# The end of the head-size-8 attention stage written out step by step, with other banks and fewer unread products

**Profiler page.** One profiled execution on the slowest core, in us unless ns is written; L12 is line 12 of the kernel. 1 busy time (PEld: TensorE's weight loads), 2 busy tenths in 40 slices (PEclk: granted clock), 3 DMA queues, 4 the chain that ended last, 5 costly groups with the idle time before them and its releaser, 6 DMA issues. The chain is left out here.

```text
span 3522.1 us, 96791 instructions
## 1 busy us (share of the span) xinstructions
PE 3457.5 (98%) x39199; PEld 3077.1 (87%) x39199; DVE 2319.1 (66%) x3902; ACT 2104.8 (60%) x5278; POOL 1290.1 (37%) x1278
## 2 busy tenths in 40 slices
PE   8999999999999999999999999899999999999999
PEld 6777778787888899999999999889999999998888
DVE  5788866665455567676776676656666666667454
ACT  4777777776334666566566556566666666665343
POOL 5333333332343243333333333433333333334332
PEclk9999999999999999999999999999999999999999
DMA  4444433321100100000000000000000000000000
GB/s 105 114 107 109 98 87 84 89 76 54 46 0 0 37 2 2 2 1 1 2 1 2 1 2 2 23 7 5 3 5 3 5 3 5 3 3 1 20 22 23
DMA packets 99756, 101.68 MB, mean 29 GB/s; under 512 B 31249, under 2 KB 74129, under 8 KB 99345
## 3 DMA queue, kind: packets, MB, share of 16 engines
q1 hardware_dynamic: 93408, 94.41, 10.6%
q0 software_dynamic: 5120, 1.35, 0.2%
q10 hardware_dynamic: 816, 0.08, 0.0%
HBM read 20.76 MB, written 5.24 MB: 7 GB/s over the span
## 5 line engine op out<-in xcount | busy, mean ns | idle before, releaser
L1217 POOL TENSOR_TENSOR a_probs<-a_probs,a_rsums 128x1024 f32<-128x1024 f32 x160 | 303.5, 1897 | 710.8 <-DVE a_rsums L1346 708.7
L1249 ACT ACTIVATE a_probs<-a_scores_banks,a_negmax 128x128 f32<-128x128 f32 x1280 | 371.4, 386 | 197.5 <-DVE a_negmax L1325 197.5
L1666 POOL TENSOR_TENSOR c_probs<-c_probs,c_rsums 128x616 f32<-128x616 f32 x160 | 233.9, 1462 | 618.1 <-DVE c_rsums L1795 618.1
L731 ACT ACTIVATE s_probs<-s_scoresT_banks 128x1024 f32<-128x1024 f32 (+1 forms) x320 | 327.1, 1022 | 182.7 <-PE s_scoresT_banks L908 180.4
L817 DVE TENSOR_REDUCE s_negmax<-s_scores_banks 128x8 f32<-128x1024 f32 (+1 forms) x320 | 322.2, 1007 | 134.3 <-PE s_scores_banks L890 130.9
L1703 ACT ACTIVATE c_probs<-c_scores_banks,c_negmax 128x77 f32<-128x77 f32 x1280 | 311.6, 334 | 133.9 <-DVE c_negmax L1783 133.1
L1354 DVE COPY a_probsT<-a_scores_banks 128x1024 f32<-128x1024 f32 x160 | 195.6, 1223 | 170.0 <-PE a_scores_banks L1422 169.9
L1783 DVE TENSOR_REDUCE c_negmax<-c_scores_banks 128x4 f32<-128x308 f32 x320 | 138.2, 473 | 238.8 <-PE c_scores_banks L1874 195.3
L2169 DVE SCALAR_TENSOR_TENSOR f_hidden<-f_value_bank,bias,f_gate 128x512 f32<-128x512 f32 x160 | 120.1, 750 | 246.8 <-ACT f_gate L2144 244.8
L686 POOL DMA_DIRECT2D s_q_stack<-s_shift x160 | 93.6, 585 | 488.9 <-ACT s_shift L754 482.5
L2144 ACT ACTIVATE f_gate<-f_gate_bank,bias 128x512 f32<-128x512 f32 x160 | 109.9, 687 | 260.9 <-PE f_value_bank L332 260.8
(11 more groups left out here) (319 smaller groups left out, 10473.8 us busy)
## 6 DMA issues: line engine op xcount, KB each, us to landing
s_q_stack<-front SPq DMA_DIRECT2D x192, 160.0 KB, 3.3
s_k_stack<-front SPq DMA_DIRECT2D x96, 160.0 KB, 3.8
s_out<-s_heads SPq DMA_DIRECT2D x128, 80.0 KB, 2.5
s_k_stack<-front SPq DMA_DIRECT2D x96, 96.2 KB, 3.0
x_tokens<-in_x SPq DMA_DIRECT2D x16, 320.0 KB, 3.7
out_x<-x_tokens SPq DMA_DIRECT2D x16, 320.0 KB, 2.4
s_q_stack<-s_shift POOLq DMA_DIRECT2D x160, 8.0 KB, 2.5
s_ctx_in<-in_ctx SPq DMA_DIRECT2D x16, 115.5 KB
```

What stands on the lines that cost most here:

```text
L731: nc.scalar.activation(probs[i][0:NK, :, :], scoresT[0:NK, :, :], ACT.Exp).then_inc(s_exp, 1)
L1217: nc.gpsimd.tensor_tensor(probs[n % 4][:], probs[n % 4][:], rsums[n % 2][:].unsqueeze(2).broadcast_to([P, UNIT, TOK]), ALU.mult).then_inc( ...
L1249: last_one = nc.scalar.activation(probs[n % 4][:, h, :], scores[n % 2][:, h // GROUP, h % GROUP * TOK:(h % GROUP + 1) * TOK], ACT.Exp, bia ...
L1666: nc.gpsimd.tensor_tensor(probs[n % 5][:], probs[n % 5][:], rsums[n % 2][:].unsqueeze(2).broadcast_to([P, UNIT, NK]), ALU.mult).then_inc(s ...
```

**Starting point.**

| what | us |
|---|---|
| median of three runs | 3530.03 |
| lowest, highest run | 3522.09, 3530.37 |
| time of the profiled execution | 3525.25 |
| its span | 3522.1 |
| busy PE (TensorE products) | 3457.5 (98%) |
| busy PEld (TensorE weight loads) | 3077.1 (87%) |
| busy DVE (VectorE) | 2319.1 (66%) |
| busy ACT (ScalarE) | 2104.8 (60%) |
| busy POOL (GpSimd) | 1290.1 (37%) |

**Reference program.**

```python
def _attn(x, ctx, wq, wk, wv, wo, bo, heads):        # first block, heads of size 8
    ...
    sim = jnp.einsum('bhid,bhjd->bhij', q, k) * scale
    a = jax.nn.softmax(sim, axis=-1)
    out = jnp.einsum('bhij,bhjd->bhid', a, v)
    out = out.transpose(0, 2, 1, 3).reshape(b, n, heads * dh)
    return out @ wo + bo
h1 = _ln(x, n1_g, n1_b)
x = _attn(h1, h1, q1, k1, v1, o1_w, o1_b, heads) + x
h2 = _ln(x, n2_g, n2_b)
x = _attn(h2, context, q2, k2, v2, o2_w, o2_b, heads) + x
h3 = _ln(x, n3_g, n3_b)
proj = h3 @ ff_w1 + ff_b1
a, g = jnp.split(proj, 2, axis=-1)
ff = a * jax.nn.gelu(g, approximate=False) @ ff_w2 + ff_b2
return ff + x
```

**Patch.** The loop now ends at the last unit, and what its 20 further steps did is written out once for each engine. The last five transposed score tiles alternate between `scoresT` and `scores`. The second last quad's results use `max_bank`, `even_bank` and `odd_bank`, the last quad's the four single banks of `scores` and `scoresT`. Of the 80 unread products in those steps 17 are left (12 before the wait for the last reciprocals, 5 before the last output projection). In `hold` only its conditions are shortened. Two halves of the next stage's weights are prepared at other places.

```diff
--- before.py
+++ after.py
@@ -493,7 +493,8 @@
     BURST, BURST_QUADS = 12, (18, 23, 28)
     CONSTANTS, CONSTANTS_ALL = 8, 17
     START, START_KEEP = 10, 4
-    DRAIN_KEEP = 4
+    HOLD_KEEP = 4
+    GATHER_KEEP, SPREAD_KEEP = 12, 5
 
     with ExitStack() as ctx:
         sb = lambda name, shape, dt=F32: ctx.enter_context(nc.sbuf_tensor(f"{tag}_{name}", shape, dt))
@@ -571,9 +572,13 @@
 
         def run(engine, step, prepare=lambda k: None):
 
-            for k in range(-2 * QUNITS, (TOTAL + 2) * QUNITS):
+            for k in range(-2 * QUNITS, TOTAL * QUNITS):
                 step(k)
                 prepare(k + 2 * QUNITS)
+
+        BEHIND = range(LAST_UNIT - ST_LAG, LAST_UNIT)
+        LAST_ORDER = GROUPS * TOTAL - 1
+        drain_banks = lambda n: (scoresT, scores)[(n - BEHIND[0]) % 2]
 
         def projection_at(k):
 
@@ -670,6 +675,15 @@
             m.load_tokens(sp, 2)
             run(sp, step, prepare)
 
+            last = heads[(TOTAL - 1) % 2]
+            sp.wait_ge(s_heads, GROUPS * TOTAL)
+            sp.dma_start(sums[:], last[1:P:32, :, :]).then_inc(s_sums_in, 16)
+            sp.wait_ge(s_y, 2 * (TOTAL - 1))
+            for half in range(2):
+                for b in range(2):
+                    sp.dma_start(out[:, half, b * 2 * P:(b + 1) * 2 * P],
+                                 last[64 * b:64 * (b + 1):SPREAD, :, half * 2 * P:(half + 1) * 2 * P]).then_inc(s_out_in, 16)
+
         @block.gpsimd
         def _(pool):
             def step(k):
@@ -704,6 +718,10 @@
             m.constants(pool)
             ones(k_stack[0][:].bitcast(F32), 1.0)
             run(pool, step, prepare)
+
+            pool.wait_ge(s_shift, LAST_ORDER + 1)
+            pool.dma_start(q_stack[(TOTAL - 1) % 2][31:P:32, GROUPS - 1, :].bitcast(F32), shift[LAST_ORDER % 2][:].bitcast(F32))\
+                .then_inc(s_shift_in[LAST_ORDER % 2], 16)
 
         @block.scalar
         def _(act):
@@ -768,19 +786,38 @@
                     weights[0].wait_split(act)
                 if 0 <= u < len(weights[1].units):
                     weights[1].scalar_high(act, u)
-                u = k - (TOTAL + 2) * QUNITS + 2
-                if 0 <= u < len(following.units):
-                    if u == 0:
-                        for half in range(2):
-                            act.wait_ge(s_stack[half], 16 * STACK_DMAS * TOTAL)
-                    else:
-                        act.wait_ge(s_pv, QUNITS * (TOTAL - 1))
-                    following.scalar_high(act, u)
-                if k == (TOTAL + 2) * QUNITS + ST_LAG:
-                    nc.scalar.activation(m.scratch[:], m.eps[:, 0:1], first_gelu)
+                if k == (TOTAL + 2) * QUNITS - 2:
+                    for half in range(2):
+                        act.wait_ge(s_stack[half], 16 * STACK_DMAS * TOTAL)
+                    following.scalar_high(act, 0)
+
+            def drain_exp(n):
+                NK = keys_of(TOTAL - 1)
+                act.wait_ge(s_scoresT, n + 1)
+                act.wait_ge(s_pv, n - 1)
+                nc.scalar.activation(probs[n % 2][0:NK, :, :], drain_banks(n)[0:NK, :, :], ACT.Exp).then_inc(s_exp, 1)
+
+            def drain_heads(g):
+                act.wait_ge(s_pv, LAST_UNIT - 2 * (GROUPS - 1 - g))
+                nc.scalar.copy(heads[(TOTAL - 1) % 2][:, g, :], heads_bank[:]).then_inc(s_heads, 1)
 
             weights[0].sync_params(act)
             run(act, step, prepare)
+
+            drain_exp(LAST_UNIT - 5)
+            act.wait_ge(s_maxT, LAST_ORDER + 1)
+            act.wait_ge(s_shift_in[LAST_ORDER % 2], 16 * (LAST_ORDER // 2))
+            nc.scalar.copy(shift[LAST_ORDER % 2][:], max_bank[0:GROUP * QUAD, 0:P]).then_inc(s_shift, 1)
+            drain_exp(LAST_UNIT - 4)
+            drain_heads(2)
+            drain_exp(LAST_UNIT - 3)
+            act.wait_ge(s_pv, QUNITS * (TOTAL - 1))
+            following.scalar_high(act, 1)
+            drain_exp(LAST_UNIT - 2)
+            drain_heads(3)
+            drain_exp(LAST_UNIT - 1)
+            drain_heads(4)
+            nc.scalar.activation(m.scratch[:], m.eps[:, 0:1], first_gelu)
 
         @block.vector
         def _(dve):
@@ -851,12 +888,33 @@
                 if 0 <= u < len(weights[1].units):
                     weights[1].vector_scale(dve, u)
                     weights[1].vector_rest(dve, u)
-                u = k - (TOTAL + 2) * QUNITS + 2
-                if 0 <= u < len(following.units):
-                    following.vector_rest(dve, u)
-
             nc.vector.memset(q_stack[0][:].bitcast(F32), 0.0).then_inc(s_ones, 1)
             run(dve, step, prepare)
+
+            def normalise(half, n, place):
+                dve.wait_ge(s_spread, 2 * n + half + 1)
+                if half == 0:
+                    dve.wait_ge(s_out_in, 16 * OUT_DMAS * (n + 1))
+                nc.vector.tensor_tensor(out[:, half, :], out[:, half, :], place[0:HALF, :], ALU.mult).then_inc(s_out, 1)
+
+            def residual(c, n, place):
+                dve.wait_ge(s_y, 2 * n + c + 1)
+                dve.wait_ge(state.s_biased, n + 1)
+                x2 = m.xpair(seq_of(n) + 2 * c)
+                nc.vector.tensor_tensor(x2, place[:, 0:2 * D].rearrange("p (a d) -> p a d", a=2), x2, ALU.add).then_inc(s_resid, 1)
+
+            following.vector_rest(dve, 0)
+            normalise(0, TOTAL - 2, max_bank)
+            normalise(1, TOTAL - 2, even_bank)
+            following.vector_rest(dve, 1)
+            residual(0, TOTAL - 2, odd_bank)
+            residual(1, TOTAL - 2, max_bank)
+            dve.wait_ge(s_sums_in, 16 * TOTAL)
+            nc.vector.reciprocal(sums[:], sums[:]).then_inc(s_rsums, 1)
+            normalise(0, TOTAL - 1, scores[:, 0, :])
+            normalise(1, TOTAL - 1, scores[:, 1, :])
+            residual(0, TOTAL - 1, scoresT[:, 0, :])
+            residual(1, TOTAL - 1, scoresT[:, 1, :])
 
         @block.tensor
         def _(pe):
@@ -891,13 +949,17 @@
                                                 k_stack[par][rows, g, a * NK:a * NK + EVEN], start=True, stop=True)
                 last.then_inc(s_scores, 1)
 
-            def scoresT_step(k):
+            def scoresT_step(k, place=scoresT):
 
                 n, par, g, half = unit_of(k), k // QUNITS % 2, k % QUNITS // 2, k % 2
                 if not live(n, LAST_UNIT):
                     return
                 NK = keys_of(quad_of(k))
-                if due(n):
+                if n == BEHIND[1]:
+                    pe.wait_ge(s_negmax, LAST_UNIT)
+                elif n > BEHIND[1]:
+                    pe.wait_ge(s_exp, n - 1)
+                elif due(n):
                     pe.wait_ge(s_exp, n)
                 if half == 0:
                     order = 5 * (k // QUNITS) + g
@@ -905,7 +967,7 @@
                 for a in range(QUAD):
                     for jj in range(2):
                         rows = slice(32 * (2 * half + jj), 32 * (2 * half + jj) + 32)
-                        last = nc.tensor.matmul(scoresT[0:NK, jj, a * P:(a + 1) * P], k_stack[par][rows, g, a * NK:(a + 1) * NK],
+                        last = nc.tensor.matmul(place[0:NK, jj, a * P:(a + 1) * P], k_stack[par][rows, g, a * NK:(a + 1) * NK],
                                                 q_stack[par][rows, g, a * P:(a + 1) * P], start=True, stop=True)
                 last.then_inc(s_scoresT, 1)
 
@@ -965,14 +1027,17 @@
 
 
                 s, n = k % QUNITS, k // QUNITS
-                if n < TOTAL - 1 or (n == TOTAL - 1 and 4 <= s < 8):
+                if n < TOTAL - 1 or 4 <= s < 8:
                     return
-                if s == 0 and n == TOTAL - 1:
+                if s == 0:
                     pe.wait_ge(s_v, 2 * TOTAL - 1)
                     pe.wait_ge(s_stack[1], 16 * STACK_DMAS * TOTAL)
-                if s == 8 and n == TOTAL - 1:
+                if s == 8:
                     pe.wait_ge(state.s_y, 2 * NORMS)
-                for i in range(DRAIN_KEEP):
+                unread(HOLD_KEEP)
+
+            def unread(count):
+                for i in range(count):
                     nc.tensor.matmul(even_bank[:], wparts[1][0][0][:, 0:P], k_stack[(TOTAL - 1) % 2][:, 0, :], start=True, stop=True)
 
             def hold_first(k):
@@ -1101,6 +1166,56 @@
 
             run(pe, step, prepare)
 
+            def spread_sums(half, n, place):
+                for b in range(2):
+                    for r in range(2):
+                        col = (2 * b + r) * P
+                        last = nc.tensor.matmul(place[0:HALF, col:col + P], m.select[0:HALF, b, 2 * half + r, :], sums[:],
+                                                start=True, stop=True)
+                last.then_inc(s_spread, 1)
+
+            def result_of(c, n, place):
+                for i in range(2):
+                    tok = slice((2 * i + c) * P, (2 * i + c + 1) * P)
+                    for half in range(2):
```

(38 more changed lines are left out.)

**After the run.** About level: a run takes 0.35% less time than it did.

| what | before | changed |
|---|---|---|
| median of the runs, us | 3530.20 | 3519.26 |
| lowest run, us | 3522.09 | 3506.04 |
| ratio of changed to before, 95% interval | | 0.9965, 0.9951 to 0.9979 |
| time of the profiled execution, us | 3525.25 | 3565.41, second one 3522.15 |
| its span, us | 3522.1 | 3563.6, second one 3520.4 |

What follows compares the result with a forecast made beforehand. A chain of small dependent steps, padded by unread products, was taken to bound the end, with TensorE nearly always busy. Savings of 3 and 10 us made 13: 3530 - 13 = 3517 us; predicted 3516 us, range 3506 to 3524 us.

Steps and rivals of the forecast that it cites:

- second part: Last copy of heads to next stage's first product, 19.9 us before: earlier gathers, fewer unread products; about 9.8 us left, 10 saved.
- about 11 us, so 3 us are saved: From the end's start to the last copy of heads: ScalarE's own work plus second last quad's products remain, 14.1 us before.
- first part: The end's start at 854.1 us to the last copy of heads at 868.2 us: 14.1 us before, 3 us saved.
- the sum of the chain: Up to the last copy of heads: exponentials, copies, maxima, cast, waits, and second last quad's spreading and output products, about 11 us.
- The other side: TensorE's clock at half for some 40 us into feed-forward: 20 us lost against 13 saved, 3537 us; slower given 0.04.

**Why the prediction was right in its time, and where it missed.**

The prediction said: about 13 us saved, 3516 us, 3506 to 3524 us, faster by over 0.3% at 0.58. Measured were 3519.26 us, and by the ratio 12.4 us less than before, with 7 to 17 us in the interval. In the profiles only 6.7 to 6.9 us of it are seen in the end, and no profile accounts for the rest, so that 12.4 lies so near 13 can't be credited to the sum alone.

**Main cause.** TensorE ran almost without a gap through the end of the kernel before, and 80 of its products, at 0.233 us each some 18.6 us, were read by nobody. The change takes 63 of them out, and moves the groups so that the rest of the chain can close up. These are the windows over that end (length, busy PE, PEld, DVE, ACT and POOL, granted clock, DMA share, GB/s) and the lines from its last copy of heads on:

```profile
854.00:868.00 14.00, 13.74 (x176) 9.81 (x176) 5.69 (x7) 8.18 (x12) 0.57 (x1) 1.00 0.01 2
868.00:888.00 20.00, 19.79 (x107) 16.77 (x105) 4.19 (x7) 1.66 (x3) 0.00 (x0) 1.00 0.06 20
```

```profile
868.48 1.25 PE L1087 MATMUL s_odd_bank<-s_w_out,s_out 80*128 80x160 f32 x8
869.46 2.13 PE L976 MATMUL s_even_bank<-s_k_stack,s_w_high 128*128 128x512 f32 x8
...
871.42 1.25 PE L1087 MATMUL s_odd_bank<-s_w_out,s_out 80*128 80x160 f32 x8
...
872.71 0.49 DVE L796 TENSOR_TENSOR x_tokens<-s_odd_bank,x_tokens 128x320 f32<-128x320 f32 x1 [2.45 <-PE s_odd_bank L1087]
...
876.23 1.04 PE L1029 MATMUL s_max_bank<-s_sums,select 80*80 80x128 f32 x8
...
877.31 0.68 DVE L804 TENSOR_TENSOR s_out<-s_out,s_max_bank 80x512 f32<-80x512 f32 x1 [3.25 <-PE s_max_bank L1029]
```

Behind the last copy of heads (868.18 us) the stage took 19.9 us, and the change leaves 10.0 to 10.3 us. This splits in three. From the last copy to the last quad's spreading products there are 3.9 us (4.1 in the first profile) instead of 8.05. Before, both output groups of the second last quad and 24 unread products ran there one behind the other, and the reciprocal came only behind VectorE's addition of the second output group. Now the output groups come ahead of the copy, and 12 unread products lie in the wait for the reciprocal. From the spreading to the next stage there are 6.1 us instead of 11.85. With the unread products alone taken out, and the old banks kept, that stretch took 8.0 us at a clock of 1.00, so 3.8 us of it are unread products and 1.9 us the one bank; 1.45 us of these stand in that profile as waits for VectorE. The three make 9.8 us.

**The prediction's second part.** It said that 10 us are saved behind the last copy, by earlier gathers, fewer unread products and short handovers. The size was right. The wait was another: it counted from the copy through the gathers to the multiplication (0.55, 2.45 and about 2 us, so 5.0), and the profiles have 4.8 to 5.2 us there, but what ended last was the other branch, sums, reciprocal and spreading. The fourth gather was issued 2.4 to 2.5 us after the copy and landed 2.0 us later, 0.3 to 0.7 us before the multiplication started. In the kernel before it was the same: the last one was issued at 874.6 us and landed at about 876.6, the multiplication started at 877.31, right behind the spreading. With fewer unread products in the old order, the core's DMA engines were done with the gathers by 879.5 us and the spreading started at 880.38. So it was not the late gathers that held the end up before; that the two branches are nearly equally long made the number come out, and that is luck. The wait for the one bank isn't in the prediction's words.

**Neither half of the change did it alone.** With only the unread products reduced, in the old order, the kernel took 3529.8 us against 3529.5 us: the end shrank by 1.8 us, with the clock at half for 20 us. The changed kernel, with a fall of 17 us itself, had an end of 27.1 to 27.3 us against 32.2 us there. What the old order gives with so few unread products at full clock was not measured. With the new order and banks but all 80 unread products back, the end shrank by 0.8 us, at the full clock; the kernel took 3522.6 us against 3529.5 us, an interval that includes no difference. The prediction listed both halves without a word on this.

**The step that missed: "about 11 us, so 3 us are saved" in the first part.** In both profiles of the changed kernel this part takes 17.0 us, where it took 14.1 before: 3 us lost instead of 3 saved. The reason is TensorE's clock. It fell to 0.50, the lower of its two levels (1.2 and 2.4 GHz), some 3 us into the new code and stayed there for 17 us; a 16-product value group then takes 1.08 us instead of 0.64, an output group 2.34 instead of 1.25. With eight unread products put back in this part the one profile has the clock at 1.00: 12.4 us for the part, 22.3 us for the whole end. With sixteen put back it held in this part too, in both kernels that had them, and in all four profiles with no unread product in this part it fell (two of the changed kernel, one of it without its last 17 unread products, one in the old order). From that I estimate 11 to 12 us for the part without them and without a fall (eight products at 0.233 us, less the 0.7 us wait in which some ran), so the sum of the chain was about right and its clock was not. By the same rows the fall costs the changed kernel some 5 us of the end, 27.1 against 22.3 us, or 6 us by that estimate.

**The other side that was named.** The prediction gave this fall as the way to end slower: half clock for some 40 us, into the feed-forward part, at a price of 20 us. It came, but in the changed kernel it was over, after 17 us, before that part began: the clock rose while the 12 unread products ran in the wait for the reciprocal. Without any unread product in the end the clock stayed at 0.50 until about 890.5 us, 3 us into the next stage, and the end took 30.7 us. The Trainium skill has this in "TensorE: Matmul & The Clock Gate", in its part on the HAM clock gate: the throttled state is the default and activity releases it. The kernel without unread products and the changed kernel agree with that, 0.50 against 1.00 at the spreading products. The first profile of the changed kernel has a stretch that doesn't: some 102 us at 0.50 with TensorE busy throughout (85.00 us of 85.00 in the window from 455 us). There activity didn't release the clock, and the measurement decides.

**What stays open.** How many executions have the fall, and so where the whole 12.4 us come from. Both profiles of the changed kernel have it, and most of its times form two groups, six at 3506.0 to 3512.0 us with a mean granted clock of 0.995 to 0.998, and nine at 3517.9 to 3522.7 us with 0.991 to 0.994 (one more took 3527.5 us, and five 3561 to 3575 us). The second profile is of the upper group. But the kernel with eight products more had a time of 3518.5 us with no fall in its end (its clock was low around 450 us instead), so the groups can't be put down to this fall alone. The profiled ends are 6.7 to 6.9 us shorter than before, the runs 12.4 us; at the same granted clock over the run, 0.997, the kernel before took 3519.5 to 3522.5 us (four times) and the changed one 3507.7 us (once), 12 to 15 us apart, which is about what an end with no fall would give. No profile of the changed kernel without the fall was taken, and that more unread products in the first part keep the clock rests on three profiles, one of each kernel.

**What to carry to other kernels.**

In a stage's tail, look at what each wait is for: see which of two nearly equal branches ends last, keep finished work of the quad before out of the way of the last one, give each of the last results a bank of its own, and put the unread products that keep the clock into waits that exist anyway, as far as there are waits. Taking out unread products and shortening the chain belong together; one without the other shortened this end by 0.8 to 1.8 us (the 1.8 us with a fall of the clock in it), both together by 6.7 to 6.9 us with such a fall, and by 11.7 us where eight more unread products kept the clock. When unread products go, read the granted clock in windows of a microsecond before you trust a sum: a busy share near 1 doesn't say at which clock.

**What the hardware showed that was not expected.**

- In the changed kernel the clock fell with hardly any idle TensorE ahead of it: 2.94 us busy of 3.00 at a clock of 1.00, then one wait of 0.68 us, and 0.50 before it was over. In the first profile it was even at 0.50 for some 102 us of full work (85.00 us busy of 85.00).
- Where the fall came in the first part with the new order, it came at the same place: at the wait for a copy of heads, some 3 us into the end, in both profiles of the changed kernel and in that without unread products.
- Unread products in a wait cost little, and with them the clock came back: 12 of them took 4.8 to 5.0 us mostly at half clock, and the products behind them started 0.27 to 0.51 us after the reciprocal's end. With the clock at 1.00 they took 3.05 us and the products behind them started 0.05 us after it. Without them that start was 0.06 us after it, and the clock stayed at 0.50.
